# A leaf bisection over fifteen rows only, and one POOL copy moved ahead, in an eight-core graph-layer kernel

**Trace summary.** How to read it: one execution, slowest core, us unless ns; L and a number is a source line. 1 busy time by engine, 2 the same in 40 slices (tenths; PEclk the granted TensorE clock), 3 DMA queues, 4 the chain that set the end, 5 groups by cost and what they waited for, 6 DMA issues and landing times.

```text
span 717.9 us, 13945 instructions; the slowest of 8 cores (714.4 to 717.9 us)
## 1 busy us (share of the span) xinstructions
PE 399.5 (56%) x2444; PEld 319.2 (44%) x2444; DVE 646.0 (90%) x4708; ACT 246.9 (34%) x965; POOL 281.4 (39%) x1166
## 2 busy tenths in 40 slices
PE   4992037776665544433323512763000499999995
PEld 3882036665554443322211411551000377887773
DVE  6778999999999999999999899999999578888883
ACT  1220013333333434333332221992000145454542
POOL 1661026666666655555555000332000034444441
PEclk9999999999999999999999999996555589999997
DMA  5000000000000000000000000340000002112121
GB/s 93 1 2 0 0 2 0 3 2 1 2 1 2 3 1 2 1 2 2 1 2 3 0 14 7 90 109 3 0 0 0 0 18 66 56 55 56 56 68 44
DMA packets 9404, 13.87 MB, mean 19 GB/s; under 512 B 2666, under 2 KB 3298, under 8 KB 9315
## 3 DMA queue, kind: packets, MB, share of 16 engines
q1 hardware_dynamic: 9315, 12.97, 6.9%
HBM read 9.03 MB, written 3.93 MB: 18 GB/s over the span
## 4 chain that ended last, share of the span: by engine, by line
DVE 52%; PE 23%; issue 18%; ACT 3%; DMA 2%; POOL 2%; POOLq 0%; DVEq 0%; ACTq 0%; SPq 0%
PE bank L2090 10%; DVE F L1005 3%; DVE yv L972 3%; DVE bank L963 2%; DVE bank L993 2%; DVE bank L956 2%; PE bank L2155 2%; DVE q L1010 2%; DVE lf L794 2%; DMA xin<-in_x_dram 2%; DVE nw L997 2%; DVE qg L1024 2%; DVE k L1019 2%; DVE rv L981 1%; DVE Qs L542 1%
## 5 line engine op out<-in xcount | busy, mean ns | idle before, releaser
L1583 ACT ACTIVATE sq<-bank 119x1 f32<-119x1 f32 (+58 forms) x118 | 19.6, 166 | 255.7 <-PE bank L1958 255.7
L1966 PE MATMUL bank<-F,yv 119*119 119x2 f32 (+58 forms) x236 | 42.9, 250 | 104.1 <-DVE yv L972 102.7
L1966 PEld LDWEIGHTS bank<-F,yv 119*119 119x119 f32 (+58 forms) x236 | 32.6, 192 | 125.2 <-DVE yv L972 125.1
L1938 PE MATMUL bank<-C,F 118*118 118x118 f32 (+58 forms) x236 | 53.5, 322 | 34.3 <-DVE F L1000 32.1
L1777 POOL TENSOR_TENSOR colp<-LQ,RPS 118x1 f32<-118x1 f32 (+58 forms) x117 | 22.0, 188 | 103.9 <-ACT RPS L1545 103.7
L1877 POOL TENSOR_TENSOR outL<-outA,outH 121x512 fp32r<-121x512 f32 x16 | 20.7, 1293 | 99.6 <-DVE outH L435 99.6
L1863 POOL TENSOR_TENSOR prn<-pr,rsum 128x512 f32<-128x512 f32 x32 | 33.2, 1059 | 56.0 <-DVE rsum L1493 56.0
L1938 PEld LDWEIGHTS bank<-C,F 118*118 118x118 f32 (+58 forms) x236 | 32.2, 190 | 44.4 <-DVE F L1000 41.9
L1946 PE MATMUL bank<-C,F 118*118 118x118 f32 (+58 forms) x236 | 51.4, 313 | 0.0
L1962 PE MATMUL bank<-F,LQ 119*119 119x1 f32 (+58 forms) x236 | 40.5, 240 | 0.0
L1971 PE MATMUL bank<-C,cols 118*118 118x1 f32 (+58 forms) x234 | 40.3, 240 | 0.1
(11 more groups left out here) (572 smaller groups left out, 1723.6 us busy)
## 6 DMA issues: line engine op xcount, KB each, us to landing
xin<-in_x_dram SPq DMA_DIRECT2D x16, 240.0 KB, 2.9
xres<-in_x_dram SPq DMA_DIRECT2D x16, 240.0 KB, 3.0
out_dram<-res SPq DMA_DIRECT2D x16, 240.0 KB, 2.5
w_sb<-in_L_gnn_W_dram SPq DMA_DIRECT2D x2, 256.0 KB
C<-consts_dram SPq DMA_DIRECT2D x1, 326.0 KB, 4.3
gwb<-in_L_gnn_g_w_dram SPq DMA_DIRECT2D x1, 60.0 KB
thb<-in_L_gnn_th_w_dram SPq DMA_DIRECT2D x1, 60.0 KB
phb<-in_L_gnn_ph_w_dram SPq DMA_DIRECT2D x1, 60.0 KB
```

Of the source, the lines that this page charges most:

```text
L1938: mm(bank[0][0:n, 0:n], spread(F[0:n, 3 * k + 4:3 * k + 5], n), ident[0:n, 0:n], start=True, stop=True).then_inc(s_row, 1)
L1966: mm(bank[4][0:m, k:k + 129:128], spread(yv[0:m, k:k + 1], m), F[0:m, 3 * k + 2:3 * k + 4], start=True, stop=True).then_inc(s_dy, 1)
```

**Timings so far.**

- median of 3 runs: 718.71 us (717.97 to 728.42)
- the profiled execution: 719.77 us; span 717.9 us on its slowest core, 714.4 to 717.9 us over the eight
- VectorE busy: 646.0 us, 90%
- TensorE busy: 399.5 us, 56%
- POOL busy: 281.4 us, 39%
- ScalarE busy: 246.9 us, 34%

**Task.**

```python
Ln = dinv[:, None] * (diag(degv) - A) * dinv[None, :]      # 120 x 120
_, U = jnp.linalg.eigh(Ln)
agg = einsum('vn,bvd->bnd', U, relu(layernorm(x)))         # x: 128 x 120 x 512
out = relu(agg @ W1 + b1) @ W2 + b2
g, th, ph = pooled and plain 1x1 convolutions of out over the vertices
f = softmax(th @ ph)                                       # 512 x 256 a batch
z = batch_norm(conv(f @ g)) + out
return x + einsum('nv,bvd->bnd', U, z) + z
```

**Change tried.** In the first round of `bisect` the comparison of the counts, its sum, the TensorE product behind it and the two small updates cover the n rows of the call, which is 15 in the first call and 120 (as before) in the second. In POOL's program the copy of the second batch's first-layer rows, `fetch(1, 1)`, stands ahead of `lower_out(0, 0)` instead of behind it.

```diff
-                below = shifted(Qs, N, TRIED_FIRST)
-                ch.link(TT(below, by_row(cnt[:, 0:TRIED_FIRST], N, TRIED_FIRST), by_shift(index, N, TRIED_FIRST), ALU.is_le))
-                dve.tensor_reduce(CC[:, :], below, AX, ALU.add).then_inc(s_ind, 1)
+                below = shifted(Qs, n, TRIED_FIRST)
+                ch.link(TT(below, by_row(cnt[:, 0:TRIED_FIRST], n, TRIED_FIRST), by_shift(index[:, 0:n], n, TRIED_FIRST), ALU.is_le))
+                dve.tensor_reduce(CC[:, 0:n], below, AX, ALU.add).then_inc(s_ind, 1)
 
                 dve.wait_ge(s_cs, call)
-                ch.link(TT(t1[0:N], bank[2][0:N, 0:1], wk[0:N], ALU.mult))
-                ch.mark(TT(lo[0:N], lo[0:N], t1[0:N], ALU.add))
+                ch.link(TT(t1[0:n], bank[2][0:n, 0:1], wk[0:n], ALU.mult))
+                ch.mark(TT(lo[0:n], lo[0:n], t1[0:n], ALU.add))
...
             fetch(0, 0)
+            fetch(1, 1)
             lower_out(0, 0)
-            fetch(1, 1)
             fetch(2, 0)
...
-            def count_shifts(call):
+            def count_shifts(call, n):
 
                 pe.wait_ge(s_ind, call)
-                mm(bank[2][0:N, 0:1], CC[0:N, :], ones[0:N, 0:1], start=True, stop=True).then_inc(s_cs, 1)
+                mm(bank[2][0:n, 0:1], CC[0:N, 0:n], ones[0:N, 0:1], start=True, stop=True).then_inc(s_cs, 1)
...
-                count_shifts(1)
+                count_shifts(1, LEAF)
...
-            count_shifts(2)
+            count_shifts(2, N)
```

**Estimate beforehand.** The prediction priced two short serial stretches apart, the leaf bisection and the start of the output stage, and added them: 718.7 - 2.2 - 1.8 = 714.7 us, with a range of 713.0 to 716.6 us.

**After the run.** Change in run time: -0.58%.

| | before | after |
|---|---|---|
| median | 718.57 us (4 runs) | 714.19 us (4 runs, 714.12 to 714.44) |
| the profiled execution | 719.77 us | 714.13 us |
| span of its slowest core | 717.9 us | 712.3 us |

The ratio of the times is 0.9942, 95% interval 0.9923 to 0.9962: 4.4 us less by the medians, against a forecast of 714.7 us. The ratio leaves out the run of 728.42 us, which fell in a second, slower state that some executions show, and it comes to 4.2 us. The spans of the slowest cores differ by 5.6 us, more than the times do; the mean span of the eight cores fell by 4.4 us (715.9 to 711.6 us).

What follows compares the result with a forecast made beforehand.

Steps and rivals of the forecast that it cites:

- The leaf is serial, and its saving reaches the end: Leaf bisection: VectorE works alone while TensorE idles over eleven microseconds; nothing else fills the gap of 2.2 us removed.
- the leaf's term: Leaf bisection, comparison and sum over 150 instead of 1200 elements: 1.09 + 1.10 = 2.2 us removed.
- The VectorE part: Leaf comparison from 1.41 us to 0.32 us, by a subtraction of that size, and sum from 1.40 to 0.30 us.
- 0.1 us set beside it: Narrower weights of the product after the leaf's sum: perhaps another 0.1 us, left out of the forecast.
- POOL's copy held up all of TensorE's queue: Output stage start: second batch's first product waits for POOL's copy, with the first batch's projections behind it; about 1.8 us.
- The subtraction did not come back as a wait: POOL's lower part, ready near 571.4 us, is wanted only after four slow projection passes of 0.43 us.
- that term: Copy ahead in the output stage: product near 569.75 us, projections near 570.4 instead of 572.2 us, about 1.8 us.
- The clock's recovery moves with the work: Output stage: TensorE's low clock recovers within it; if recovery did not move with the work, half the second gain goes.
- the second gain: About 1.8 us from POOL's copy standing ahead of the lower part at the start of the output stage.

**Why the prediction was right, and where its terms were off.**

The kernel became 4.4 us faster (718.57 to 714.19 us; forecast 714.7 us), and the two parts of the change make that up separately. With the fifteen-row leaf alone it took 715.99 us against 718.68 us, 2.7 us less. With POOL's copy alone ahead of the lower part it took 716.89 us, 1.8 us less. Together that is 4.5 us, which is the whole gain within the measurement: against the same runs of the kernel before (718.68 us) the whole change took 4.5 us less.

- **The leaf is serial, and its saving reaches the end.** This held. From the start of the comparison to the first use of the summed counts it was 3.50 us before and 0.95 us after, on every core. With this part alone, the scaling that ends the eigenproblem, some 490 us later, started 2.8 us earlier (560.8 against 563.6 us, means of eight cores), so the steps in between took none of the shift back. The 0.2 us or so beyond 2.55 us are there when the second bisection starts, at about 440 us. With the copy alone, which changes nothing ahead of that point, it started 0.2 us earlier too, so this much is scatter between executions.
- **The size of the leaf's term was too small: 2.2 us forecast, 2.55 us measured.** The VectorE part was right: 1.41 and 1.40 us became 0.32 and 0.31 us, which is 2.18 us. The step that failed was to leave the product out of the sum, with 0.1 us set beside it. VectorE sits idle until that product is done, and its wait fell from 0.65 to 0.31 us. With the VectorE work narrow and the product kept at 120 columns the wait was 0.65 us again and the stretch 1.31 us, so the width of the weights is worth the missing 0.35 us.
- **POOL's copy held up all of TensorE's queue.** This held. TensorE idled 2.92 us for a copy of 0.29 us that stood behind a subtraction of 1.26 us in POOL's program, while POOL had been idle for 74 us. With the copy ahead POOL makes it right behind the first batch's copy, before those 74 us of idle, and TensorE idles 0.78 us, for the output that it really needs. The subtraction did not come back as a wait: it was ready at 568.69 us, and its first reader among the projection passes started at 569.26 us, behind four others.
- **The size of that term was too small as well: 1.8 us forecast, 2.07 us measured at the start of the projections.** The forecast began the second batch's product 0.10 us after the start of the rounding to the upper part and gave it 0.65 us, which put the projections 0.3 us behind the rounding's end. The product begins 0.02 us after that start, and 0.46 us later TensorE takes the next instruction, so that the product fits almost wholly beside the rounding's 0.43 us and the projections start 0.05 us behind it. The 0.42 us from the product's start to the projections' (571.80 to 572.22 us) stood in the trace before; the two passes' busy time of 0.75 us is not the time for which they keep TensorE from the next instruction.
- **The clock's recovery moves with the work, but loosely.** The forecast said that half of the second gain would go if the recovery did not move with the work. It moved: by the means of eight cores the granted clock was back at full speed at 575.6 us before and at 571.7 us after, 3.9 us earlier (worked out from the clock's shares in windows, as in the last section), while the projections started 4.85 us earlier (571.94 and 567.09 us). The stretch that holds the recovery, from the first pooled reduction to the first maximum of the scores, took 4.4 us on average before and 4.7 us after, which hides about 0.3 us of the gain. It also averaged 4.7 us with the fifteen-row leaf alone, where POOL's order is the old one, and 4.5 us with the copy alone. The stretch is above 4.5 us on 17 of 24 cores in the three profiles with the shorter leaf and on 4 of 16 in the two without it. So the loss leans to the leaf rather than to the copy, but with one profile of each kernel that is not shown, and its cause stays open. Behind that stretch little changes: from the first maximum to the last residual sum it is 133.7 us before and 133.8 us after on the slowest cores, and 133.4 and 133.6 us as means of eight.

The main cause is thus the sum of two waits taken out of serial stretches: 2.55 us in the leaf and 2.07 us ahead of the first projections, less some 0.3 us at the clock's recovery. Followed through by means of eight cores, the projections started 4.85 us earlier, the first maximum 4.6 us and the last residual sum 4.4 us. That the total came out within half a microsecond of the forecast is partly luck: two terms that were too small (0.35 and 0.3 us) met a small loss that was not in the sum.

**What to carry to other kernels.**

In a stretch where one engine works and the others wait, as in the leaf here, a narrower operand can be worth its full time (2.18 us of VectorE work), and the hand-over behind it belongs to the sum (0.35 us): cut the next engine's operand to the same width and price the wait, not only the instructions. When an engine that is mostly idle releases a busy one, look at what stands ahead of the release in its program; a copy whose input has been ready for 74 us should not stand behind an operation whose input has just arrived. To price a shift, compare the same points of the work on all cores of both traces: here the spans of the slowest cores said 5.6 us, and the times and the mean span of the cores 4.4 us.

**What was not expected of the hardware.**

TensorE's clock came back at different moments on cores that run the same program. The windows below are first of core 3 and then of core 6, both of the kernel before. A line has the window and its length in us, the busy times of PE, PEld, DVE, ACT and POOL with their instruction counts, then the granted clock as a share of full speed (0.50 is 1.2 GHz and 1.00 is 2.4 GHz), and the DMA share and GB/s.

```profile
572.00:574.00 2.00, 2.00 (x7) 1.51 (x5) 0.00 (x0) 0.61 (x2) 0.00 (x0) 0.50 0.00 0
574.00:576.00 2.00, 1.64 (x7) 0.71 (x6) 1.48 (x3) 0.29 (x1) 0.00 (x0) 0.79 0.00 0
576.00:578.00 2.00, 2.00 (x16) 1.86 (x15) 1.67 (x4) 1.75 (x3) 0.00 (x0) 1.00 0.00 0
```

```profile
572.00:574.00 2.00, 2.00 (x6) 1.69 (x7) 0.00 (x0) 0.61 (x2) 0.00 (x0) 0.50 0.00 0
574.00:576.00 2.00, 1.64 (x4) 0.81 (x3) 1.26 (x3) 0.00 (x0) 0.00 (x0) 0.50 0.00 0
576.00:578.00 2.00, 2.00 (x8) 1.72 (x7) 0.67 (x4) 0.80 (x3) 0.00 (x0) 0.50 0.00 0
578.00:580.00 2.00, 2.00 (x12) 1.79 (x12) 1.50 (x3) 1.24 (x1) 0.00 (x0) 0.69 0.00 0
```

TensorE was busy in much the same way on both. A share of 0.79 means that 0.42 of the window ran at 0.50, so core 3 had the full clock back at about 574.8 us, 3.1 us after its projections began (571.7 us). Core 6 had it back at about 579.2 us, 7.0 us after its own (572.2 us). The stretch up to the first maximum was 4.2 us on core 3 and 5.8 us on core 6, and core 6 was the slowest of the run, 717.9 us against 715.6 us; of these 2.3 us the stretch holds 1.6 us, and 0.5 us were there when the projections began. In the kernel after the slowest core had 5.1 us in this stretch, 0.7 us less, while the mean of the eight cores was 0.3 us more. So the 5.6 us between the two spans hold about 1 us that is the scatter of single cores. What decides the moment on a core stays open; it was not tried.
